# Both halves of the attention scores shifted on VectorE, first batch staged alone, wide router logits, halved last unit

**Trace summary.** How to read it: one execution, slowest core, us unless ns; L and a number is a source line. 1 busy time by engine, 2 the same in 40 slices (tenths; PEclk the granted TensorE clock), 3 DMA queues, 4 the chain that set the end, 5 groups by cost and what they waited for, 6 DMA issues and landing times.

```text
span 503.7 us, 9018 instructions
## 1 busy us (share of the span) xinstructions
PE 479.5 (95%) x2977; PEld 385.5 (77%) x2977; DVE 374.3 (74%) x741; ACT 375.9 (75%) x757; POOL 83.1 (16%) x132
## 2 busy tenths in 40 slices
PE   4798998999999999999999999999999999999995
PEld 3567776777887878888888888888888888888884
DVE  5449587888879687866977697778669776877775
ACT  2457576776969687887878788878878877888773
POOL 5736298673220000000000000000000000000000
PEclk9999799999999999999999999999999999999999
DMA  5900000001302020040031004000400130050001
GB/s 145 320 29 7 10 3 14 2 15 32 139 1 85 0 85 2 3 167 1 1 115 55 0 2 169 1 0 3 167 1 0 44 128 1 0 191 0 21 1 42
DMA packets 15156, 25.20 MB, mean 50 GB/s; under 512 B 3490, under 2 KB 11527, under 8 KB 13063
## 3 DMA queue, kind: packets, MB, share of 16 engines
q1 hardware_dynamic: 11136, 22.05, 12.3%
q0 software_dynamic: 2592, 2.10, 2.3%
q10 hardware_dynamic: 1382, 0.49, 0.4%
HBM read 22.82 MB, written 1.18 MB: 48 GB/s over the span
## 4 chain that ended last, share of the span: by engine, by line
PE 83%; DVE 8%; issue 4%; ACT 3%; DMA 1%; ACTq 1%; DVEq 0%
PE ps L1215 11%; PE ps L1217 11%; PE ps L1216 11%; PE ps L1202 11%; PE ps L1204 11%; PE ps L1203 11%; PE ps L1117 4%; PE ps L1105 3%; PE ps L1133 2%; PE ps L1138 2%; DVE least L800 1%; PE ps L1177 1%; DVE rT_sb L816 1%; PE ps L1176 1%; ACT g_sb L724 1%
## 5 line engine op out<-in xcount | busy, mean ns | idle before, releaser
L851 DVE TENSOR_TENSOR h_lo<-g_sb,h_hi 128x512 fp32r<-128x512 f32 x256 | 170.1, 688 | 78.1 <-ACT h_hi L731 78.1
L724 ACT ACTIVATE g_sb<-ps,cols 128x512 f32<-128x512 f32 x256 | 174.8, 686 | 68.1 <-PE ps L1204 67.8
L731 ACT ACTIVATE h_hi<-g_sb 128x512 fp32r<-128x512 f32 x256 | 154.1, 631 | 0.0
L1215 PE MATMUL ps<-h_hi,w_hi 128*128 128x512 f32 x256 | 103.1, 403 | 0.0
L1217 PE MATMUL ps<-h_hi,w_lo 128*128 128x512 f32 x256 | 101.2, 395 | 0.0
L1202 PE MATMUL ps<-x_hi,w_hi 128*128 128x512 f32 x256 | 101.1, 395 | 0.0
L1216 PE MATMUL ps<-h_lo,w_hi 128*128 128x512 f32 x256 | 101.0, 394 | 0.0
L1204 PE MATMUL ps<-x_hi,w_lo 128*128 128x512 f32 x256 | 100.1, 391 | 0.0
L1203 PE MATMUL ps<-x_lo,w_hi 128*128 128x512 f32 x256 | 99.8, 390 | 0.0
L1217 PEld LDWEIGHTS ps<-h_hi,w_lo 128*128 128x128 f32 x256 | 48.0, 188 | 11.9
L1204 PEld LDWEIGHTS ps<-x_hi,w_lo 128*128 128x128 f32 x256 | 48.0, 188 | 11.3
(11 more groups left out here) (122 smaller groups left out, 480.0 us busy)
## 6 DMA issues: line engine op xcount, KB each, us to landing
cwb_even<-cw_rows SPq DMA_DIRECT2D x8, 1024.0 KB, 5.0
cwb_odd<-cw_rows SPq DMA_DIRECT2D x8, 1024.0 KB, 4.7
w_hi<-in_L_ffn_W_dram POOLq DMA_DIRECT2D x2, 1024.0 KB, 9.1
x_sb<-in_x_dram SPq DMA_DIRECT2D x4, 256.0 KB, 5.2
w_in<-in_L_ffn_W_dram SPq DMA_DIRECT2D x1, 1024.0 KB, 6.2
out_dram<-xn SPq DMA_DIRECT2D x4, 256.0 KB, 2.3
ctx_sb<-in_ctx_dram ACTq DMA_DIRECT2D x4, 115.5 KB
v_st<-v_sb SPq DMA_DIRECT2D x8, 38.5 KB
```

What stands on the lines that cost most here:

```text
L724: nc.scalar.activation(g_sb[:, k, :], ps[:, k, :], ACT.Gelu_apprx_tanh, bias=b1_c[:, e * NF + k:e * NF + k + 1]).then_inc(gelu_done, 1)
L731: nc.scalar.activation(h_hi[:, u % 2, k, :], g_sb[:, k, :], ACT.Copy).then_inc(hi_done, 1)
L851: nc.vector.tensor_tensor(h_lo[:, u % 2, k, :], g_sb[:, k, :], h_hi[:, u % 2, k, :].bitcast(F32), ALU.subtract).then_inc(lo_done, 1)
L1215: mm(yb, w2_hi[:, w], hh, start=k == 0, stop=False)
```

**Starting point.**

- time before, median of 3 runs: 505.62 us (504.99 to 509.12)
- the profiled execution's own time: 505.52 us
- its span: 503.7 us
- busy in the span: TensorE, VectorE, ScalarE, GpSimd: 479.5, 374.3, 375.9, 83.1 us
- busy between 55 and 75 us: TensorE, VectorE, ScalarE, GpSimd: 18.68, 15.24, 14.36, 12.55 us
- busy between 200 and 485 us: TensorE, VectorE, ScalarE: 285.00 (1281 matmuls), 216.42, 228.77 us
- reciprocal, its product, residual, per batch on VectorE: 0.947, 0.292, 0.338 us
- one exponential of 128 x 616 on ScalarE: 0.750 us
- granted clock between 0 and 35 us; 35 and 55 us: 1.00; 0.86

**Task.**

```python
x = x + tanh(g_xattn) * attn(layernorm(x), ctx)     # 16 heads of 8, 77 context rows of 96
x = x + tanh(g_ffn) * moe(layernorm(x))

def attn(x, y):                                      # softmax over the context
    q = x @ Wq.T + bq ; k, v = split(y @ Wkv.T + bkv)
    return (softmax(q k^T / sqrt(8)) v) @ Wo.T + bo
def moe(cur):                                        # R = 4 rounds, E = 4 experts, F = 512
    for r in range(4):
        cw = top-2 gate weights of (cur @ Wg[r] + bg[r])
        y_e = gelu(cur @ W1[e] + b1[e]) @ W2[e] + b2[e]
        cur = cur + sum_e cw[e] * y_e
```

**Change tried.**

- Attention: VectorE subtracts the minimum from both halves, and ScalarE takes one exponential per half (before: one for the first half, eight for the second). A half's score bank is free after its shift. All engines' orders in a batch are laid anew, as is the order of the bank jobs.
- Start: chunk 0 is split for normalisation and q into batch 0 ("a") and batches 1 to 3 ("b"); VectorE stages k of batch 0 (before: GpSimd); 20 matmuls of the identity with itself are put ahead of and between the first work, and one in each batch's third group of transposes.
- Routes of two chunks: the logits are taken with the router's weights stationary and 512 columns moving, copied by ScalarE in four parts and transposed back, where they were 16 matmuls with the activations stationary. Router, gate and weights come one unit later.
- Last unit: the down product, the share, the addition, the transposes, the last step and the store go in two halves.

```diff
-        shifted = early("shifted", [P, 2, HM])
+        shifted = early("shifted", [P, 2, 2, HM])
...
+        WARM_PT = (0, 0, 1)
...
             def exponentials(b, half):
                 if b >= 2 and half == 0:
                     written(act, ("PT", b - 2, 2))
-                if half == 0:
-                    act.wait_ge(sub_done, b + 1)
-                    nc.scalar.activation(prob[:, b % 2, 0:2 * HM], shifted[...], ACT.Exp, scale=-1.0)
-                else:
-                    act.wait_ge(least_done, 2 * b + 2)
-                    for h in range(2 * HQ, H):
-                        q, j = h // HQ, h % HQ
-                        t = nc.scalar.activation(prob[:, b % 2, h * M:(h + 1) * M], ps[:, SC + q, j * M:(j + 1) * M],
-                                                 ACT.Exp, scale=-1.0, bias=least[:, b % 2, h:h + 1])
+                act.wait_ge(sub_done, 2 * b + half + 1)
+                nc.scalar.activation(prob[:, b % 2, 2 * half * HM:2 * (half + 1) * HM],
+                                     shifted[:, half, :, :].rearrange("p q n -> p (q n)"), ACT.Exp, scale=-1.0)
...
             for b in range(B):                       # ScalarE
+                if c < NC and r == R_XN:
+                    move_xn(c)
                 move_pt(b, 0)
...
+                move_pt(b, 1)
                 if b + 1 < B:
                     exponentials(b + 1, 0)
-                move_pt(b, 1)
+                move_pt(b, 2)
...
             for b in range(B):                       # VectorE
                 if b >= 3:
                     add_residual(b - 3)
+                if b >= 2:
+                    normalise_o(b - 2)
+                if c < NC and r == R_LOW:
+                    low_q(c)
                 if b + 1 < B:
                     smallest(b + 1, 0)
-                if b + 1 < B:
-                    shift(b + 1)
-                if b >= 2:
-                    normalise_o(b - 2)
...
+                if b == ROUTER0_SLOT:
+                    router(0)
+                if b + 1 < B:
+                    shift(b + 1, 0)
                 if b + 1 < B:
                     smallest(b + 1, 1)
+                    shift(b + 1, 1)
...
             def scores(b, half):                     # TensorE
-                if b >= 1 and half == 0:
-                    pe.wait_ge(sub_done, b)
-                if b >= 1 and half == 1:
-                    pe.wait_ge(exp_done, 2 * b)
+                if b >= 1:
+                    pe.wait_ge(sub_done, 2 * b + half - 1)
...
             for b in range(B):
+                if c < NC and r == R_CTX:
+                    transpose_ctx(c)
                 if b + 1 < B:
                     scores(b + 1, 0)
                 transpose_probs(b, 0)
+                if b + 1 < B:
+                    scores(b + 1, 1)
...
                 if b >= 1:
                     weigh_values(b - 1)
-                if b + 1 < B:
-                    scores(b + 1, 1)
                 transpose_probs(b, 1)
                 transpose_probs(b, 2)
...
+            def warm(out, n):
+                for _ in range(n):
+                    mm(out, ident[:, :], ident[:, :], start=True, stop=True)
...
+            def wide_logits(q):
+                wg = wg_w[:, ROUTES[q][0] // NC, :, :].rearrange("p t w -> p (t w)")
+                for n, i in enumerate(ROUTES[q]):
+                    mm(ps[:, 6 + n, :], wg, x_hi[:, i % NC, :], start=True, stop=False)
+                    m = mm(ps[:, 6 + n, :], wg, x_lo[:, i % NC, :], start=False, stop=True)
+            def move_logits(q):                      # ScalarE
+                for t in range(TC):
+                    rows = slice(32 * t, 32 * t + 2 * E)
+                    m = nc.scalar.activation(lgs[rows, :, :], ps[rows, 6:8, t * P:(t + 1) * P], ACT.Copy)
+            def transpose_logits(q):
+                for n in range(2):
+                    m = tr(ps[:, 6, n * P:n * P + k], lgs[0:k, n, :], ident[0:k, 0:k])
...
-            weigh_values(B - 1)
-            project_o(B - 2)
             up(0)
             transpose_x(2)
+            weigh_values(B - 1)
             transpose_weights(1)
+            project_o(B - 2)
...
-                down(u)
-            transpose_cur(NC - 1)
+                if u + 1 < UNITS:
+                    down(u)
+            down_half(0)
+            down_half(1)
+            transpose_cur_half(0)
+            transpose_cur_half(1)
```

More of the change, by code:

```diff
@@ L335, in flamingo_gated_block @@
                 reads(("V", c), "act")
+            if c < NC and r == R_K:
+                reads(("K", c), "act")
             if b in XT_AT:
@@ L358, in bank, with batches, part_of, measured @@
             return ps[:, jobs[key][2], :]
-        LN = [(0, 0), (0, 1), (0, 2), (0, 3), (1, 0), (1, 1), (1, 2), (1, 3)]
+        LN = [(0, "a"), (0, "b"), (0, 1), (0, 2), (0, 3), (1, 0), (1, 1), (1, 2), (1, 3)]
+        Q_PARTS = ["a", "b", 1, 2, 3]
+        def batches(part):
+            if part == "a":
+                return range(0, 1)
+            if part == "b":
+                return range(1, TC)
+            return range(TC * part, TC * (part + 1))
+        def part_of(b):
+            return "a" if b == 0 else "b" if b < TC else b // TC
+        def measured(norm, part):
+            return sum(len(batches(p)) for _, p in LN[:LN.index((norm, part)) + 1])
+        def columns(part):
+            at = batches(part)[0] % TC
+            return slice(at * L, (at + len(batches(part))) * L)
         POOL_LN = {3: (0, 2), 6: (0, 3), 9: (1, 0), 12: (1, 1), 15: (1, 2)}
-        NORMALISE = {3: 2, 7: 3}
+        NORMALISE = {3: 2, 6: 3}
         MOMENTS = {1: (0, 2), 5: (0, 3), 7: (1, 0), 10: (1, 1), 14: (1, 2)}
-        SPLIT_X = {11: 0, 13: 1}
+        SPLIT_X = {12: 0, 13: 1}
         def chunks(q):
@@ L457, in _ @@
                 spread_weights(q)
-            for c in range(NC):
+            for c in range(NC - 1):
                 sp.wait_ge(fin_done, c + 1)
@@ L461, in _ @@
                              out_sb[:, TC * c:TC * c + TC, :]).then_inc(out_st, 16)
-            sp.wait_ge(out_st, 16 * NC)
+            for h in range(2):
+                at = slice(TC * (NC - 1) + TC // 2 * h, TC * (NC - 1) + TC // 2 * (h + 1))
+                sp.wait_ge(fin_done, NC + h)
+                sp.dma_start(out_v[:, at, :], out_sb[:, at, :]).then_inc(out_st, 16)
+            sp.wait_ge(out_st, 16 * (NC + 1))
         @block.gpsimd
@@ L696, in _ @@
                     move_ctx(c)
-                if c < NC and r == R_XN:
-                    move_xn(c)
+                move_pt(b, 1)
                 if b + 1 < B:
                     exponentials(b + 1, 0)
-                move_pt(b, 1)
+                move_pt(b, 2)
+                if c < NC and r == R_V:
+                    move_v(c)
                 if c < NC and r == R_K:
@@ L705, in _ @@
                     stage_q(c)
-                move_pt(b, 2)
-                if c < NC and r == R_V:
-                    move_v(c)
+                if b == CWT0_AT:
+                    move_cwT(0)
+                if b in XT_AT:
+                    move_cur(XT_AT.index(b))
                 if b + 1 < B:
@@ L769, in moments @@
                 if norm == 0:
-                    dve.wait_ge(x_in[c], 16)
+                    dve.wait_ge(x_in[batches(c)[0] // TC], 16)
                 else:
                     dve.wait_ge(x1_done, TC * (c + 1))
-                for b in range(TC * c, TC * (c + 1)):
+                for b in batches(c):
                     nc.vector.bn_stats(stats[:, b, :], x_sb[:, b, :]).then_inc(bn_step, 1)
-                dve.wait_ge(bn_step, TC * (LN.index((norm, c)) + 1))
-                for b in range(TC * c, TC * (c + 1)):
+                dve.wait_ge(bn_step, measured(norm, c))
+                for b in batches(c):
                     nc.vector.bn_aggr(mv[:, b, :], stats[:, b, :]).then_inc(mv_ready, 1)
             def normalise(c):
-                dve.wait_ge(rstd_ready, c + 1)
-                for b in range(TC * c, TC * (c + 1)):
+                dve.wait_ge(rstd_ready, LN.index((0, c)) + 1)
+                for b in batches(c):
                     nc.vector.tensor_scalar(xn[:, b, :], x_sb[:, b, :], mv[:, b, 0:1], rstd[:, b:b + 1],
@@ L786, in low_q, with stage_k0 @@
             def low_q(c):
-                dve.wait_ge(q_hi_done, c + 1)
-                nc.vector.scalar_tensor_tensor(out=q_lo[:, c % 2, :], in0=bank(("Q", c)), scalar=bq_s[:, 0:1],
-                                               in1=q_hi[:, c % 2, :].bitcast(F32),
+                g, at = batches(c)[0] // TC % 2, columns(c)
+                dve.wait_ge(q_hi_done, Q_PARTS.index(c) + 1)
+                nc.vector.scalar_tensor_tensor(out=q_lo[:, g, at], in0=bank(("Q", c))[:, at], scalar=bq_s[:, 0:1],
+                                               in1=q_hi[:, g, at].bitcast(F32),
                                                op0=ALU.add, op1=ALU.subtract).then_inc(job_dve, 1)
+            def stage_k0():
```

(140 more changed lines are left out.)

156 lines of the change are left out of this document (96 added, 60 removed).

**After the run.** New time over old: 0.9711, so faster.

The kernel after takes 492.89 us (median of 4, 490.97 to 493.16) where the kernel before, in the same session, takes 507.19: a ratio of 0.9711 (95% interval 0.9656 to 0.9767). The profiled execution took 493.16 us, its span is 491.4 us, against 505.52 and 503.7 before.

The account below looks back on a forecast made before the run. Attention was taken to have no engine full for long, the expert stage to be bound by TensorE. Gains of 4.5 + 3.5 + 3.3 + 0.5 + 1.2 = 13 us off 505.6 gave 492.6 us, range 485 to 501.

Parts of the forecast that it names:

- 0.3 us a batch, 4.5 us in all: Attention stage: fusing eight small exponentials per batch relieves ScalarE, VectorE nearly fills, so 0.3 us a batch, 4.5 us, is gained.
- my sum of engine times: Attention stage: VectorE's work per batch adds up to 4.8 us, about 5.9 with its other shares, against a 6.7 us period.
- Reordering at the transition gives 0.5: Passage from attention to the expert stage: the new order saves 0.5 us.
- The start gives 2 us and the warming 1.5: Start: earlier first scores, batch 0 normalised alone, give about 2 us; warming matmuls perhaps 1.5 of the slow stretch.
- Sixteen small matmuls become 1.15 us, 3.3 in all: Expert stage: per pair, sixteen logit matmuls (1.7 us) become four wide ones and two transposes (1.15); six pairs return 3.3 us.
- Halving the end returns 1.2 us: End: halving the chain of full-width steps after the last contribution returns about 1.2 us.
- The rival, 512 us: Attention: VectorE becomes the limit, 12.8 us paid over 16 batches plus 2 for the router, outweighing 8.5 gained; slower given 0.05.

**Why the prediction was right, and where its terms were not.**

The forecast was 492.6 us and the kernel takes 492.89. That the two lie so close is partly luck. By the marks of the two traces the start, the attention stage and the transition gained 5.7 us where 8.5 were forecast, and the expert stage and the end 6.6 where 4.5 were. The forecast also subtracted from 505.6 us, while the median of the kernel before was 507.19 in the session of the result.

**The main cause.** Of the 12.3 us of span, 5.7 come before the first expert share, and they need the fused exponential and the rest of the attention change (new orders, new start, warming) together. With eight exponentials put back into the finished kernel that share came at 153.0 us, for 130.6 in the finished kernel and 136.3 before the change. The kernel took 0.6% longer than before the change, 18 us worse than with the fused ones: between 28 and 110 us TensorE waited 11.6 us for them, and the granted clock was 0.83 between 28 and 98 us where the finished kernel has 1.00. With the fused exponential alone in the old orders the share came at 142.5 us and the kernel also took 0.6% longer: it was 4.3 us ahead at the ninth batch, and lost that and more behind two pauses of TensorE, of 1.74 and 2.44 us, each with a granted clock of 0.50 for 8 us or more behind it. With both it takes 2.9% less. That TensorE may overwrite the scores as soon as they are shifted is not what does it: with that wait moved back behind the exponential the kernel took 492.95 us. The orders have room for a 0.71 us exponential between two score halves and none for a 1.83 us set; the fused exponential needs orders in which VectorE's longer work delays nobody.

The other 6.6 us come behind the first share, from the wide logits (4.0), one transpose moved by a unit (1.3) and the halved end (1.3).

**"0.3 us a batch, 4.5 us in all": too low, and part of it was lost again.** The reasoning was that VectorE nearly fills, and it does (19 of 20 us). From the second batch to the last the gain was 7.3 us. Between batches 4 and 12 it was 6.2 us in 8 batches, 0.8 each: I left TensorE's order as it was, though VectorE's 14 us of waiting for scores showed that both engines had slack to give. One part my sum of engine times did not hold at all is the half clock. Before, TensorE paused behind VectorE until 49.2 us and the granted clock was 0.50 from 50 to 56 us; after, it is 1.00 throughout 28 to 98 us, and the batch in that stretch gained 3.5 us. How much of the gain this is stays open: the four batches from 4 on gained 3.0 us and the four from 8 on, where both kernels read 1.00, gained 3.2. Then 1.7 us were given back from batch 12 to 15, where the router (3.1 us from 99.95 us on) stands ahead of the shift. TensorE had pauses there, of 1.0 us before 103.9 and 0.7 us before 106.8, and the granted clock was 0.50 from 107 to 113 us. The router's place was not tried by itself.

**"Reordering at the transition gives 0.5": nothing showed.** The kernel after is 5.7 us ahead at the last batch and 5.7 at the first expert share.

**"The start gives 2 us and the warming 1.5": this step failed.** The first scores came 3.5 us earlier, but the second batch's came 1.55 us later than before. The low part of q for batches 1 to 3 stood on VectorE behind the normalisation of the next chunk, 2.22 us there, where four such steps had taken 1.11 in the kernel before; TensorE paused from 18.2 to 20.8 us and then ran at half pace until 27. With those two VectorE steps swapped the kernel took 488.75 us, 4 us less, so the gain that I had forecast was there and was lost in large part by this one place. I read what the start brought forward, and not what VectorE's list put behind it. The warming matmuls did more than their part: without any of them the kernel took 496.87 us, 4 us more, where I had given them 1.5.

**"Sixteen small matmuls become 1.15 us, 3.3 in all": right in kind, a little low.** The measured 0.66 us per pair of chunks makes 4.0 for six, since the two transposes cost 0.11 us on TensorE and not the 0.27 put down for them. ScalarE did take the four extra evictions, 0.38 us each, without making TensorE wait, as forecast: TensorE was busy for all 285 us from 200 to 485 us. With the old logits put back the stage from the first share to the end took 364.8 us for 360.8.

**Not forecast: 1.3 us at the fifth unit.** The transpose of the third route's weights moved one unit later. Before, TensorE waited there for VectorE (1.0 us ahead of the transpose at 155.52 us); after, that wait is gone, and the spacing of the shares of units 4 and 5 fell from 5.10 to 3.76 us. The wait was for the weights that VectorE was still working out. The diff had this line; I passed over it. It was not run by itself.

**"Halving the end returns 1.2 us": right**, 1.3 measured from the share of unit 56 to the end of the span. The last contribution, addition, transposes and final step take 0.50, 0.44, 0.45 and 0.48 us in place of 0.76, 0.70, 0.67 and 0.75.

**The rival, 512 us, with VectorE as the limit and its 0.80 us paid in every batch**, did not come true. The fused exponential without the orders took 510.5 us, near that number, but not by that mechanism: VectorE was busy for 56.9 of the 70 us between 28 and 98 us, and the kernel was level with the one before at batch 12 (95.57 for 95.08 us). What it lost it lost behind single pauses of TensorE and at half clock.

**What to carry to other kernels.**

Work moved between engines and the orders around it are one change: each may lose by itself (here 0.6% for either kernel that lacked the other half, and one of the two even had the 6.6 us of the expert stage) and the pair gain 3%, so neither should be dropped on a test of it alone. In a start that is brought forward, list what each engine does between the first and the second item, not only before the first; here one swap of two steps was worth 4 us. To judge parts of a change in a kernel whose early stage scatters by some microseconds, cut the span at a mark behind which the runs repeat to 0.1 us. Here the wide logits gave 4.0 us behind the first expert share, while the whole time with the old ones put back was only 1.6 us longer by the ratios.

**What the runs showed of the hardware that was not expected.**

- **The granted clock may read full while matmuls run at half pace.** In the kernel before it reads 1.00 from 0 to 35 us, yet four transposes take 1.18 us at 20 us and 0.68 later, and the transposes of the projection weights start 0.21 us apart from 7.57 us on. Warmed by 12 matmuls from 2.6 us on, the kernel after starts the same transposes 0.11 us apart from 7.89 us on, a factor that fits the two levels of 1.2 and 2.4 GHz. There a fall to 0.50 is recorded, after it had been fast. So at a start the durations are to be read, not the clock column.
- **A pause of TensorE costs more than itself.** After TensorE's pause of 2.64 us up to 20.81 us the kernel after had a granted clock of 0.51 from 21 to 28 us; with the pause cut to 0.50 us by swapping two steps on VectorE the clock stayed at 1.00 up to 80 us, and 2.1 us less of pause became 4 us less of time.
- **Normalisation on VectorE takes twice as long beside GpSimd's arithmetic.** In the kernel before, four 128 x 128 steps took 1.11 us at 10.5 us and 2.50 us at 73 us, where GpSimd was multiplying and subtracting; a minimum beside such work kept its 0.79 us. The Trainium skill, SBUF — State Buffer, "Who interferes with whom", says that this kind of step (tensor_scalar) can take a port pair that VectorE and GpSimd share, which whoever issues first holds while the other waits, and that reductions never contend on this chip. The two durations agree with both; the ports themselves no trace shows. Why the four took 2.22 us at 18 us in the kernel after, where GpSimd was mostly issuing the weights' transfers, as it also was at 10.5 us in the kernel before, no run shows.
